# Second attention: the output projection of a tile behind the next tile's transpositions

### Which function is being tuned?

```python
x = x + tanh(g_xattn[0]) * _L0_xattn_ref(_layernorm(x), ctx_1024, ...)        # 8 heads of 64
x = x + tanh(g_ffn[0])   * _L0_ffn_ref(_layernorm(x), ...)                    # best 1 of 8 experts
x = x + tanh(g_xattn[1]) * _L1_xattn_ref(_layernorm(x), ctx_1024, ctx_1024, mask_B_ik0, ...)
x = x + tanh(g_ffn[1])   * _L1_ffn_ref(_layernorm(x), ...)                    # best 2 of 8 experts
```

```python
q = einsum('bsd,hde->bhse', queries, Wq); k = ...; v = ...
scores = einsum('bhqe,bhke->bhqk', q, k) / sqrt(HD)      # keys beyond valid_lens get -1e6
attn = softmax(scores)
out = einsum('bhqk,bhke->bhqe', attn, v)                 # heads side by side: 128 columns
return out @ Wo                                          # the output projection
```

### What does the change do?

In each step of TensorE's loop the output projection of tile t-2 moves from behind the scores to the place between the second group of transpositions and the query product. The two waits that stood in front of the query product (for ScalarE's copies of `xn_t` and `xo_t`) now stand in front of the projection and hold in steps without a query product too. Nothing is added or taken away, and no other engine's code changes.

```diff
@@ -866,6 +866,21 @@
                 pe.wait_ge(s.q_t, below(t + 1))
                 pe.wait_ge(s.xo_t, NT + below(t - 4))
                 pe.wait_ge(s.res, NT + below(t - 2))
+                i = one(t + 1)
+                if i is not None:
+                    pe.wait_ge(s.xn, NT + i + 1)
+                    nc.tensor.transpose(xn_ps, xn[:, i % 2, :], ident).then_inc(s.xn_turned, 1)
+                i = one(t - 4)
+                if i is not None:
+                    pe.wait_ge(s.xo, NT + i + 1)
+                    nc.tensor.transpose(xo_ps, xo[:, i % RING, :], ident).then_inc(s.xo_turned, 1)
+                i = one(t - 1)
+                if i is not None:
+                    pe.wait_ge(s.exp, NT + i + 1)
+                    turn_probs(i, 0)
+                    turn_probs(i, 1)
+                pe.wait_ge(s.xn_t, NT + below(t + 2))
+                pe.wait_ge(s.xo_t, NT + below(t - 3))
                 i = one(t - 2)
                 if i is not None:
                     pe.wait_ge(s.normed, NT + i + 1)
@@ -873,21 +888,6 @@
                                      ).then_inc(s.mixed, 1)
                 i = one(t + 1)
                 if i is not None:
-                    pe.wait_ge(s.xn, NT + i + 1)
-                    nc.tensor.transpose(xn_ps, xn[:, i % 2, :], ident).then_inc(s.xn_turned, 1)
-                i = one(t - 4)
-                if i is not None:
-                    pe.wait_ge(s.xo, NT + i + 1)
-                    nc.tensor.transpose(xo_ps, xo[:, i % RING, :], ident).then_inc(s.xo_turned, 1)
-                i = one(t - 1)
-                if i is not None:
-                    pe.wait_ge(s.exp, NT + i + 1)
-                    turn_probs(i, 0)
-                    turn_probs(i, 1)
-                i = one(t + 1)
-                if i is not None:
-                    pe.wait_ge(s.xn_t, NT + i + 1)
-                    pe.wait_ge(s.xo_t, NT + below(t - 3))
                     nc.tensor.matmul(q_ps, wqkvo1_sb[:, 0, :], xn_t[:, i % 2, :], start=True, stop=True).then_inc(s.q, 1)
                 i = one(t - 1)
                 if i is not None:
```

More of the change, by code:

```diff
@@ L868, in pe_second @@
                 pe.wait_ge(s.res, NT + below(t - 2))
-                i = one(t - 2)
-                if i is not None:
-                    pe.wait_ge(s.normed, NT + i + 1)
-                    nc.tensor.matmul(mix_ps, heads_t[:, i % 2, :], wout1_g[:, :], start=True, stop=True
-                                     ).then_inc(s.mixed, 1)
                 i = one(t + 1)
@@ L886, in pe_second @@
                     turn_probs(i, 1)
+                pe.wait_ge(s.xn_t, NT + below(t + 2))
+                pe.wait_ge(s.xo_t, NT + below(t - 3))
+                i = one(t - 2)
+                if i is not None:
+                    pe.wait_ge(s.normed, NT + i + 1)
+                    nc.tensor.matmul(mix_ps, heads_t[:, i % 2, :], wout1_g[:, :], start=True, stop=True
+                                     ).then_inc(s.mixed, 1)
                 i = one(t + 1)
                 if i is not None:
-                    pe.wait_ge(s.xn_t, NT + i + 1)
-                    pe.wait_ge(s.xo_t, NT + below(t - 3))
                     nc.tensor.matmul(q_ps, wqkvo1_sb[:, 0, :], xn_t[:, i % 2, :], start=True, stop=True).then_inc(s.q, 1)
```

### Where does the old version spend its time?

One profiled execution on the slowest core, in us unless ns is written; L12 is line 12 of the kernel. 1 busy time (PEld: TensorE's weight loads), 2 busy tenths in 40 slices (PEclk: granted clock), 3 DMA queues, 4 the chain that ended last, 5 costly groups with the idle time before them and its releaser, 6 DMA issues.

```text
span 457.5 us, 9067 instructions
## 1 busy us (share of the span) xinstructions
PE 337.9 (74%) x3044; PEld 281.8 (62%) x3044; DVE 278.5 (61%) x741; ACT 188.5 (41%) x494; POOL 213.3 (47%) x222
## 2 busy tenths in 40 slices
PE   2968999736998989378888888624686876786930
PEld 1547888516998888255566665412686776786920
DVE  1599999573554444478888888468343334453526
ACT  3566776531222222146666665324222222232304
POOL 0376887116566654533141320003676576566633
PEclk9999999956999999679999999755599789888885
DMA  7791000101011110860000000000111111111136
GB/s 218 305 349 32 19 24 19 36 1 46 30 42 42 42 36 36 273 186 13 8 14 14 13 13 15 11 8 1 46 42 47 41 43 39 47 42 41 42 94 212
DMA packets 19358, 29.52 MB, mean 65 GB/s; under 512 B 4349, under 2 KB 11313, under 8 KB 19185
## 3 DMA queue, kind: packets, MB, share of 16 engines
q1 hardware_dynamic: 14625, 19.75, 13.2%
q0 software_dynamic: 3968, 8.13, 5.4%
q10 hardware_dynamic: 720, 1.05, 0.8%
HBM read 21.71 MB, written 7.21 MB: 63 GB/s over the span
## 4 chain that ended last, share of the span: by engine, by line
PE 50%; DVE 13%; issue 10%; POOL 9%; DMA 6%; ACT 5%; another core or an unknown queue 3%; SPq 2%; DVEq 0%; ACTq 0%; POOLq 0%
PE ps L1162 20%; PE ps L1171 11%; PE ps L911 3%; DVE sums_rec L736 3%; PE ps L844 3%; PE ps L907 3%; POOL work L558 3%; POOL xn L569 2%; DMA base<-y_scratch 2%; ACT probs_t L805 2%; PE ps L1152 2%; DMA b_down<-in_b 2%; POOL xo L553 2%; PE ps L872 2%
## 5 line engine op out<-in xcount | busy, mean ns | idle before, releaser
L1162 PE MATMUL ps<-xg_t,score_mat 128*128 128x128 f32 x680 | 96.7, 295 | 28.2 <-DVE score_mat L1211 15.2
L1162 PEld LDWEIGHTS ps<-xg_t,score_mat 128*128 128x128 f32 x680 | 89.2, 208 | 33.6 <-ACT xg_t L1183 27.8
L1110 POOL DMA_INDIRECT y_scratch<-y_out,ids_put x62 | 64.4, 1039 | 56.6 <-DVE y_out L1236 25.2
L1103 POOL DMA_INDIRECT xg<-xn_scratch,ids_get x62 | 62.1, 1002 | 28.3 <-issue 18.1
L1171 PE MATMUL ps<-w_down,work 128*128 x496 | 71.1, 291 | 0.6 <-ACT work L1195 0.3
L1171 PEld LDWEIGHTS ps<-w_down,work 128*128 128x128 f32 x496 | 65.7, 206 | 1.1 <-issue 1.0
L1183 ACT COPY xg_t<-ps 128x128 f32<-128x128 f32 x62 | 16.4, 265 | 101.1 <-PE ps L1152 60.3
L1226 DVE TENSOR_TENSOR work<-ps,b_up 128x512 f32<-128x512 f32 x39 | 26.9, 689 | 35.7 <-PE ps L1162 17.8
L1220 DVE TENSOR_TENSOR work<-ps,work 128x512 f32<-128x512 f32 x23 | 15.9, 690 | 36.1 <-PE ps L1162 15.3
L1211 DVE COPY score_mat<-shared 128x512 f32 (+1 forms) x62 | 33.1, 537 | 6.2 <-issue 6.2
L827 POOL TENSOR_SCALAR xn<-base,mv_rows,rs_rows 128x128 f32<-128x128 f32 x16 | 12.9, 806 | 40.3 <-ACT rs_rows L755 36.0
(11 more groups left out here) (189 smaller groups left out, 661.4 us busy)
## 6 DMA issues: line engine op xcount, KB each, us to landing
shared<-in_w SPq DMA_DIRECT2D x1, 4096.0 KB, 18.6
xn_scratch<-xo SPq DMA_DIRECT2D x32, 64.0 KB, 1.6
shared<-in_w SPq DMA_DIRECT2D x1, 2048.0 KB, 10.5
base<-y_scratch SPq DMA_DIRECT2D x6, 256.0 KB, 3.8
res<-in_x SPq DMA_DIRECT2D x1, 1024.0 KB, 7.1
xg<-xn_scratch,ids_get POOLq DMA_INDIRECT x62
y_scratch<-y_out,ids_put POOLq DMA_INDIRECT x62
k_sb<-in_const SPq DMA_DIRECT2D x1, 628.5 KB, 8.2
```

Of the source, the lines that this page charges most:

```text
L1103: pool.indirect_dma_start(xg[:, t % ROWS_RING, :], None, xn_dram, bass.IndirectOffsetOnAxis(ap=ids_get[:, t:t + 1].bitcast(U32), axis=0)). ...
L1110: pool.indirect_dma_start(y_dram, bass.IndirectOffsetOnAxis(ap=ids_put[:, j:j + 1].bitcast(U32), axis=0), y_out[:, j % ROWS_RING, :], None ...
L1162: last = nc.tensor.matmul(bank[:, c % 4 * P:(c % 4 + 1) * P], w_slot[:, q, c * P:(c + 1) * P], xg_t[:, q, :], start=True, stop=True)
```

### How fast was the old version?

| | |
|---|---|
| time, median of 3 runs | 462.92 us (460.71 to 463.82) |
| the profiled execution: its time, its span | 459.59 us, 457.5 us |
| busy share of the span | PE 74%, PEld 62%, DVE 61%, POOL 47%, ACT 41% |
| mean granted TensorE clock | 0.88 of full speed |
| second attention, first to last reciprocal of the sums | 203.19 to 294.38 us |
| steps between two reciprocals in it | 15: two of 5.93 us, eleven of 6.04, one of 5.93, one of 7.00 |

### What did the forecast say?

TensorE and VectorE were taken to wait on each other, the projection standing for the heads in a 6.04 us step. Terms summed to 14.5 us off the 462.92 median: 448.5 us, range 444.5 to 453.5.

### Faster or slower?

Change in run time: -3.1%.

The changed kernel takes 447.2 us in the median (10 runs, 443.72 to 450.06) against 461.61 for the kernel before (10 runs, 459.16 to 463.82). The ratio is 0.9686, with a 95% interval of 0.9648 to 0.9724: 14.5 us less, between 12.7 and 16.2. Forecast were 448.5, in a range from 444.5 to 453.5, and a gain of 14.5.

The account below looks back on a forecast made before the run.

Parts of the forecast that it names:

- steps 2 and 3: Loop steps where VectorE's idle time before the reciprocal, 0.68 us each, would be saved: 1.4 us.
- steps 4 to 9: Loop steps where VectorE's idle time before the reciprocal, 0.72 us each, would be saved: 4.3 us.
- steps 10 to 14: Loop steps without statistics of later rows; TensorE's loop would shorten by 1.02 us each: 5.1 us.
- step 16: Step without scores: transpositions start once the exponential is there, at full clock, 4.65 in place of 7.00: 2.35 us saved.
- step 17 and to the routing: Last residual no longer waits for ScalarE's copy of `xo_t`: 0.57 us saved; nothing counted for the rest.
- What the wait was: TensorE stands 0.73 us a step before the projection, waiting for the heads; behind the eight transpositions no wait is left.
- Who is the bound next: After the change VectorE bounds steps 2 to 9; TensorE's loop, 5.02 us, bounds steps 10 to 14 by 0.09 us.
- VectorE's 5.32 us: VectorE's own work per step in steps 4 to 9, 6.04 - 0.72, below which a step can't get.
- The new wait: The projection now waits for ScalarE's copies of both transposed rows, done before TensorE gets there (241.77 against 242.18): no cost.
- The first rival: The projection costs its whole 0.46 us on TensorE's path each step: gain 10.9, 452.0 us; chance 0.16.
- the rival in which VectorE's work stretches: VectorE's work grows from 5.32 to about 5.9 us a step and fills its idle time: 460 us; chance 0.04.
- the rival of a lower clock: Denser TensorE is granted the lower clock in this stage; 477 us with all 13 full steps at it; chance 0.03.

Follow-up runs that it names:

- run 10: The changed kernel itself timed again, beside the version with early statistics: 448.22 us, ratio 0.9678 to the kernel before.
- run 5: The kernel before, with VectorE's reciprocal of the sums cut to one of 128 columns (heads not normalised): 5.27 us a step, total time not used.
- run 4: The changed kernel with VectorE's statistics of later rows moved to the start: 445.37 us, ratio 0.9628 to the kernel before.
- run 6: The changed kernel with the reciprocal cut to one of 128 columns: 5.00 us in steps 4 to 14, total time not used.
- run 9: The kernel before, with VectorE's statistics of later rows moved to the start: 464.86 us, ratio 1.0016.
- run 1: The changed kernel with the projection's new place in steps 2 to 14 only, old place in 15 to 17: 452.51 us, ratio 0.9783 to the kernel before.
- run 2: The changed kernel with the projection's new place in steps 15 to 17 only: 460.49 us, ratio 0.9941 to the kernel before.
- run 3: The changed kernel with the projection behind the transpositions of rows, ahead of those of the probabilities: 462.78 us, ratio 0.996 to the kernel before.
- run 7: The changed kernel with the projection between the first and second four transpositions of the probabilities: 447.99 us, one execution.
- run 8: The changed kernel with the projection one place later, behind the query product and the third group of transpositions: 451.28 us, one execution.

### Why was the prediction right, and where it was not?

The forecast was made by a sum over steps. Its terms, from the reciprocals of the two profiles:

| term | forecast saving, us | measured |
|---|---|---|
| steps 2 and 3 | 1.4 | 11.86 - 10.29 = 1.57 |
| steps 4 to 9 | 4.3 | 36.22 - 31.13 = 5.09 |
| steps 10 to 14 | 5.1 | 30.18 - 24.66 = 5.52 |
| step 15 | 0.75 | 5.93 - 5.09 = 0.84 |
| step 16 | 2.35 | 7.00 - 4.81 = 2.19 |
| step 17 and to the routing | 0.57 | 6.34 - 5.60 = 0.74 |
| sum | 14.5 | 15.95 |

The intervals between reciprocals repeat within 0.02 us in run 10, the last term doesn't: there the way from the last reciprocal to the routing takes 6.01, which leaves 0.33 of it and 15.56 in all.

- **What the wait was.** Held: TensorE stood for the heads (run 5), and the reorder takes that away. The projection costs nothing on the path, as forecast (1.33 us from the first transposition of the probabilities to the third group, before and after).
- **Who is the bound next.** Held in kind: VectorE in steps 2 to 9 (runs 4, 6, 9), TensorE in steps 12 to 14 with 5.00 us where I had 5.02.
- **VectorE's 5.32 us.** This step missed its size. I took a step less the idle time; measured are 5.20. In the trace after, the reciprocal starts at 236.25, while the instruction ahead of it is reported from 236.15 to 236.33. It doesn't wait, starts 0.08 before that reported end, and takes 0.93 itself instead of 0.96. What I had left as work, the step less the idle time, held that tail. Six steps times 0.12 are 0.72 of the 0.79 us that the term is short; the rest is step 4, whose idle time was 0.79 in the trace of before and not the 0.72 that I gave it. In steps 2, 3 and 15 the same tail is 0.09 to 0.11.
- **The first steps of the TensorE-bound stretch** take 4.81 and 4.84, VectorE's own time without the statistics (4.93 less the same 0.12): TensorE had got ahead of VectorE in the steps before (its scores start at 235.71 in step 8, 0.54 us before the reciprocal, and with it in step 13) and spends that here, which I hadn't counted (0.35 us).
- **Step 16.** The full clock held, as the row with 0.73 us of idling at 1.00 had let expect; run 1 and run 2 show the lower one and the full one side by side. The Trainium skill ("TensorE: Matmul & The Clock Gate", Part 1) says that activity lifts the clock from its lower default; the trace agrees: 0.73 behind the 1.50 us of standing in run 1, 1.00 in run 2. The step took 4.81 instead of 4.65: the transpositions began 0.66 us behind the reciprocal, not 0.56, and from there it took 4.15, not 4.09.
- **The new wait** for the copies was costed at nothing. Right for the place of the change, but I took the heads for the wait that counts: runs 3 and 7 show that in both earlier places tried this wait ends last, not the heads. I had the copies end 0.4 us ahead of the transpositions and had no rival with them.
- **The first rival** (the projection costs its whole 0.46) is excluded by 5.00 us a step; the rival in which VectorE's work stretches by 5.20 us a step, less than its 5.32; the rival of a lower clock by 1.00 in every stretch from 208 us to the end of step 16.
- **The total.** The stage gave 15.95 in the profiled pair and the medians 14.4. The rest of the program differs by some microseconds from one execution to the next, and the interval of the gain, 12.7 to 16.2, holds both. So it is luck that the sum's 14.5 meets the medians' 14.4 that closely: the terms were 1.45 too small. That 447.2 lies 1.3 below 448.5 comes from the kernel before, whose median fell from 462.92 in three runs to 461.61 in ten.

### What carries over to other kernels?

On an engine that works in order, look for the instruction whose input comes last, and count what behind it needs nothing from it: that work can go in front, until it covers every wait that the moved instruction brings along. The covered time is not the gain; the gain ends where the next engine has no idle time left, which its idle time per step shows beforehand (here to within 0.12 us a step). An edit that relieves that engine can be worth nothing before and something after (here 0 and 1.3 us), so try it again.

### What did the runs show of the chip that I had not expected?

- VectorE's reported durations overlap: an instruction that waits for nothing starts about 0.08 us before the reported end of the one before it (236.25 against 236.33), so idle time counted from that end is too small by the same amount, and work that I took for 5.32 us a step ran in 5.20.
- Idle time on TensorE's weight loads in front of a product isn't all to be filled: of 0.29 us, 0.20 stayed as issue time when the wait was gone (run 8).
- The granted clock fell behind 1.50 us of standing: before the change it was 1.00 up to 288.81 and 0.50, the lower of its two levels (1.2 GHz), from 289.50 to 292.00; in run 1 it was 0.50 from 279.30 to 281.00. Steps that stood for 0.73 us each kept 1.00, and so did step 16 of run 3 behind 1.24 us. What divides the two cases is not shown.
